# Exponentials and maxima placed ahead of the filler's evictions, row moves issued by SyncE

**Profile.** How to read it: one execution, slowest core, us unless ns; L and a number is a source line. 1 busy time by engine, 2 the same in 40 slices (tenths; PEclk the granted TensorE clock), 3 DMA queues, 4 the chain that set the end, 5 groups by cost and what they waited for, 6 DMA issues and landing times. The chain is left out here.

```text
span 2261.2 us, 30875 instructions
## 1 busy us (share of the span) xinstructions
PE 2015.1 (89%) x10858; PEld 1534.2 (68%) x10858; DVE 1043.0 (46%) x2158; ACT 713.6 (32%) x1350; POOL 468.7 (21%) x1044
## 2 busy tenths in 40 slices
PE   4988989888888982399999999999999999999995
PEld 3655555565555541377788788878888888888884
DVE  3555655565555533744454555534424333233243
ACT  2434444444444341143433344422111111111111
POOL 1223232332423232111101111000121120220212
PEclk9799999999999986599998999999999999999998
DMA  5133351615243221434443555443120230221202
GB/s 172 51 98 114 99 164 67 193 53 159 84 129 112 84 94 74 152 102 171 162 174 138 190 171 186 145 168 97 46 103 19 94 112 19 94 73 48 103 19 93
DMA packets 107018, 250.36 MB, mean 111 GB/s; under 512 B 10752, under 2 KB 25344, under 8 KB 99616
## 3 DMA queue, kind: packets, MB, share of 16 engines
q1 hardware_dynamic: 92064, 207.73, 26.9%
q0 software_dynamic: 11520, 37.76, 5.3%
q10 hardware_dynamic: 3328, 3.41, 0.7%
HBM read 165.76 MB, written 79.69 MB: 109 GB/s over the span
## 5 line engine op out<-in xcount | busy, mean ns | idle before, releaser
L1223 PE MATMUL ex_bank<-ex_xT,ex_gu 128*128 128x512 f32 (+14 forms) x1656 | 345.5, 367 | 5.0 <-DVE ex_xT L1257 5.0
L1223 PEld LDWEIGHTS ex_bank<-ex_xT,ex_gu 128*128 128x128 f32 (+1 forms) x1656 | 277.1, 183 | 69.3 <-DVE ex_xT L1257 5.4
L632 DVE TENSOR_REDUCE at_nmax<-at_bank 128x1 f32<-128x384 f32 (+3 forms) x512 | 229.7, 479 | 123.3 <-PE at_bank L407 122.9
L1273 DVE TENSOR_TENSOR sh_silu<-sh_silu,sh_bank 128x512 f32<-128x512 f32 x88 | 60.6, 688 | 457.6 <-ACT sh_silu L1266 451.0
L1223 PE MATMUL sh_bank<-sh_xT,sh_gate 128*128 128x512 f32 x1056 | 255.4, 391 | 6.8 <-DVE sh_dn L1679 5.2
L1235 PE MATMUL sh_bank<-sh_dn,sh_act 128*128 128x512 f32 x1056 | 254.3, 390 | 0.0
L1223 PE MATMUL sh_bank<-sh_xT,sh_up 128*128 128x512 f32 x1056 | 253.6, 389 | 0.0
L827 ACT ACTIVATE at_PT<-at_bank 128x512 f32<-128x512 f32 (+1 forms) x384 | 194.7, 515 | 175.8 <-PE at_bank L420 164.4
L1266 ACT ACTIVATE sh_silu<-sh_bank 128x512 f32<-128x512 f32 x88 | 52.7, 599 | 592.4 <-PE sh_bank L1223 547.0
L1223 PEld LDWEIGHTS sh_bank<-sh_xT,sh_gate 128*128 128x128 f32 x1056 | 199.0, 189 | 49.4 <-issue 8.1
L1235 PEld LDWEIGHTS sh_bank<-sh_dn,sh_act 128*128 128x128 f32 x1056 | 197.6, 188 | 43.7 <-DVE sh_act L1282 2.9
(11 more groups left out here) (227 smaller groups left out, 2581.6 us busy)
## 6 DMA issues: line engine op xcount, KB each, us to landing
ex_gu_in<-gu_in SPq DMA_DIRECT2D x23, 1408.0 KB, 9.2
at_Qs<-q_dram SPq DMA_DIRECT2D x96, 256.0 KB, 4.7
ys<-sh_yk SPq DMA_DIRECT2D x17, 1024.0 KB
q_dram<-at_q_h SPq DMA_DIRECT2D x64, 256.0 KB, 3.6
xnT<-at_xT SPq DMA_DIRECT2D x16, 1024.0 KB, 5.7
sh_xT<-xnT SPq DMA_DIRECT2D x16, 1024.0 KB
ex_dn_in<-dn_in SPq DMA_DIRECT2D x23, 512.0 KB, 9.6
at_x_in<-x_in SPq DMA_DIRECT2D x8, 1024.0 KB, 5.3
```

Source lines behind the costliest of these rows:

```text
L632: last = nc.vector.tensor_reduce(nmax[:, s % 2, i:i + 1], S_ps[u][:, col:col + (i + 1) * P], AX_X, ALU.max, negate=True)
L1223: last = self.nc.tensor.matmul(self.gate_up_ps[c % 2][which][0:m, 0:w], cols(i, k), self.xT[j][:, k, 0:w], start=(step == 0), stop=(step = ...
L1273: nc.vector.tensor_tensor(silu[c % 2][0:m, 0:w], silu[c % 2][0:m, 0:w], gate_up_ps[c % 2][1][0:m, 0:w], ALU.mult).then_inc(s["product"], 1)
```

**Old kernel.**

| | before |
|---|---|
| median of 3 runs | 2262.08 us (2256.04 to 2265.38) |
| the profiled execution's own time | 2262.99 us |
| its span | 2261.2 us |
| TensorE busy | 2015.1 us, 89% |
| VectorE busy | 1043.0 us, 46% |
| ScalarE busy | 713.6 us, 32% |
| GpSimd busy | 468.7 us, 21% |
| stretch 380 to 485 us: span, TensorE busy, granted clock | 105.00 us, 91.27 us, 0.98 |

**Reference program.**

```python
x = x + layernorm(attn(layernorm(x)))        # _L0_attn_ref
x = x + layernorm(moe(layernorm(x)))         # _L0_ffn_ref
# attn:
q = (x @ q_w.T + q_b).reshape(b, s, H, 32); k = x @ k_w.T + k_b; v = x @ v_w.T + v_b
scores = where(causal, -inf, einsum('bqhd,bkd->bhqk', q, k) / 32 ** 0.5)
out = einsum('bhqk,bkd->bqhd', softmax(scores), v).reshape(b, s, 512) @ o_w.T + o_b
```

**Patch.** On ScalarE and VectorE the third exponential and the third maximum of a step come ahead of the filler's first eviction, except in the steps in `PAIRED`, which keep the order of before. SyncE issues `move_k` and `move_row`, and its other transfers are placed at given steps of a turn. Two of the four normalizations into `xn2` go to step 0 of the next turn.

```diff
+        PAIRED = (1, 2, 9, 10)
 SyncE (the new turn; move_row and move_k are those of ScalarE, with sp for act):
             def turn(b):
-                ... (x_res, spill_q/move_q 3, xnT store, x_in, spill_q 0, x1 store, ..., xn store, move_q 2)
+                for s in range(H):
+                    if s == H - 1 and has(b + 1):
+                        sp.wait_ge(scores, 3 * H * (b + 1))
+                        move_k(b + 1, KsS, kS_moved)
+                    move_row(b, s)
+                    s == 0:  spill_q(b, 2)
+                    s == 1:  move_q(b, 2); spill_q(b, 3)
+                    s == 2:  wait shifted 3 * H * b; move_k(b, KsT, kT_moved); move_q(b, 3)
+                    s == 3:  wait xT2_lo; xnT_out stores (2 halves) and xn_out store of b - 2
+                    s == 6:  x_res load
+                    s == 11: x_in load of b + 2
+                    s == 13: spill_q(b + 1, 0)
+                    s == 14: move_q(b + 1, 0); spill_q(b + 1, 1); wait x1_ready; x1_out store of b - 1
+                    s == 15: move_q(b + 1, 1)
 VectorE:
-                    first_low(b, s)
-                    maximum(b, s, 2)
-                    norm_steps(b, s, 2)
-                    second_low(b, s)
+                    if s in PAIRED:
+                        first_low(b, s)
+                        maximum(b, s, 2)
+                        norm_steps(b, s, 2)
+                        second_low(b, s)
+                    else:
+                        maximum(b, s, 2)
+                        norm_steps(b, s, 2)
+                        first_low(b, s)
 ScalarE:
                     exponentials(b, s, 0)
-                    if s == 2 and has(b) and has(b - 1):
-                        act.wait_ge(shifted, 3 * H * b)
-                        move_k(b, KsT, kT_moved)
                     take_row(b, s)
                     high_mixed(b, s)
                     exponentials(b, s, 1)
-                    move_row(b, s)
-                    first_high(b, s)
-                    exponentials(b, s, 2)
-                    second_high(b, s)
-                    if s == H - 1 and has(b + 1):
-                        act.wait_ge(scores, 3 * H * (b + 1))
-                        move_k(b + 1, KsS, kS_moved)
+                    if s in PAIRED:
+                        first_high(b, s)
+                        exponentials(b, s, 2)
+                        second_high(b, s)
+                    else:
+                        exponentials(b, s, 2)
+                        first_high(b, s)
...
                     if s == H - 1 and has(b - 1):
                         act.wait_ge(xn2_moved, 16 * b)
-                        for i in range(QT):
+                        for i in range(2):
                             normalize(xn2, y, 2, b - 1, i, xn_ready)
+                    if s == 0 and has(b - 2):
+                        for i in range(2, QT):
+                            normalize(xn2, y, 2, b - 2, i, xn_ready)
```

More of the change, by code:

```diff
@@ L309, in spill_q, with move_k @@
                     sp.dma_start(q_dram[half, c], q_h[c % 2][half][:].bitcast(F32)).then_inc(q_spilled[c], 16)
+            def move_k(n, Ks, moved):
+                for at, half in ((0, 0), (1, 0), (2, 1)):
+                    sp.dma_start(Ks[HD * at:HD * at + HD, :].bitcast(F32),
+                                  vk_h[half][HD:2 * HD, :].bitcast(F32)).then_inc(moved, 16)
             def move_q(n, c):
@@ L320, in _ @@
             sp.dma_start(x_in[:], seq(x, 1)).then_inc(x_in_s, 16)
+            sp.wait_ge(qkv_lo, 1)
+            move_k(0, KsS, kS_moved)
+            move_k(0, KsT, kT_moved)
             spill_q(0, 0)
@@ L323, in _ @@
             move_q(0, 0)
-            spill_q(0, 2)
             move_q(0, 1)
-            move_q(0, 2)
             sp.wait_ge(w_split, 6)
-            def turn(b):
[L330 to L359, removed]
@@ new lines, in move_row @@
+            def move_row(b, s):
+                n, h = head(b, s, 1)
+                if has(n):
+                    sp.wait_ge(row_taken, H * n + h + 1)
+                    sp.dma_start(Qs[QK:QK + 1, h, :].bitcast(F32),
+                                 row[:, h % 2, :].bitcast(F32)).then_inc(row_moved[h % 2], 16)
+            def turn(b):
+                for s in range(H):
[3 more added lines that the diff above has]
+                    move_row(b, s)
+                    if s == 0 and has(b):
+                        spill_q(b, 2)
+                    if s == 1 and has(b):
+                        move_q(b, 2)
+                        spill_q(b, 3)
+                    if s == 2 and has(b):
+                        if has(b - 1):
+                            sp.wait_ge(shifted, 3 * H * b)
+                            move_k(b, KsT, kT_moved)
+                        move_q(b, 3)
+                    if s == 3 and has(b - 2):
+                        sp.wait_ge(xT2_lo, C * (b - 1))
+                        for half in range(2):
+                            sp.dma_start(xnT_out[bass.ds(b - 2, 1), half].rearrange("o p c t -> p (o c) t"),
+                                         xT[half][:].bitcast(F32)).then_inc(xnT_stored, 16)
+                        sp.dma_start(seq(xn_out, b - 2), xn2[:]).then_inc(xn2_moved, 16)
+                    if s == 6 and has(b - 1):
+                        if has(b - 2):
+                            sp.wait_ge(x1_ready, QT * (b - 1))
+                        sp.dma_start(x_res[:], seq(x, b - 1)).then_inc(x_res_s, 16)
+                    if s == 11 and has(b + 2):
+                        sp.wait_ge(xT1_ps, C * (b + 2))
+                        sp.dma_start(x_in[:], seq(x, b + 2)).then_inc(x_in_s, 16)
+                    if s == 13 and has(b + 1):
+                        spill_q(b + 1, 0)
+                    if s == 14:
+                        if has(b + 1):
+                            move_q(b + 1, 0)
+                            spill_q(b + 1, 1)
+                        if has(b - 1):
+                            sp.wait_ge(x1_ready, QT * b)
+                            sp.dma_start(seq(x1_out, b - 1), y[:]).then_inc(x1_stored, 16)
+                    if s == 15 and has(b + 1):
+                        move_q(b + 1, 1)
@@ L792, in high_weights @@
                 nc.scalar.activation(halves[0][:], staged, ACT.Copy).then_inc(w_hi, 1)
[L794 to L798, removed]
             high_weights(0)
@@ L811, in _ @@
             high_q(0, 1, bank[2])
-            move_k(0, KsS, kS_moved)
-            move_k(0, KsT, kT_moved)
             high_q(0, 2, bank[3])
@@ L838, in take_row @@
                     nc.scalar.activation(row[:, h % 2, :], AV_ps[0:QT, 0:P], ACT.Copy).then_inc(row_taken, 1)
[L840 to L845, removed]
             def first_high(b, s):
```

**Forecast.** The prediction took TensorE to bound the attention turns. From 2262 us it took 52 us for the maxima and PT and 6 us for KsS, and added 6 us for new waits: 2210 us, range 2182 to 2242.

**Effect.** The kernel now needs 3.1% less time.

The changed kernel took 2191.78 us (2188.88 to 2196.32) against 2263.73 us of the kernel before in the same sessions: ratio 0.9689, 95% interval 0.9658 to 0.9721, a gain of 72 us.

What follows compares the result with a forecast made beforehand.

Steps and rivals of the forecast that it cites:

- its waits for the maxima and for PT: Attention turns: waits of 38.4 and 23.8 us come from program order; nearly all should go, 52 us the likely part.
- The two waits: TensorE's waits for the maxima and PT in attention turns, added as 38.4 + 23.8 = 62.2 us, 52 us likely gained.
- Moving rows off ScalarE: Row moves taken off ScalarE: claimed to open slack and shorten no visible wait; no gain counted.
- of KsS's 16.6 us, 6 us are gained: KsS leaves when the last query scores are done, but joins the large transfers' queue; 6 us counted as gained.
- the common queue as its danger: Rows and keys behind large transfers, three stores in step 3: 80 us lost against 58, 2284 us; slower given 0.06.
- New waits behind SyncE's transfers: KsT in step 2 and rows after the three stores of step 3 wait behind SyncE's transfers: 6 us of loss.

**Why the time came out lower than the sum, and which steps were right.**

The main cause of the gain is VectorE's order: it takes the third maximum of a step ahead of its part in emptying the filler's bank (the filler is a projection that TensorE runs between the scores). With this order new and ScalarE's left as it was, the kernel took 2191.5 us, the time of the whole change (2191.8 us); without either new order it took 2237.6 us. So the maxima are worth 46 us by these times, and 42 us by the ratios to the kernel before in the same sessions (0.9703 and 0.9887). The second cause is what the change did besides the two orders: the moves on SyncE, its transfers at new places and two normalizations in a later step. Put in without the orders, this took the kernel from 2260.8 to 2237.6 us, 23 us.

- **TensorE bounds the attention turns, and its waits for the maxima and for PT (the exponentials, whose bank it needs back) are the price of program order.** Right. In the whole change the two waits fell from 62.2 to 19.4 us, by 43 us where the sum had 52. Both orders without the moves gained 54 us in time.
- **The two waits were added as two gains of their own.** This step failed in its parts. The exponentials ahead, with the moves in place and VectorE's order old, made the kernel 12 us slower (2249.3 against 2237.6 us): PT's wait of 22 us fell to 6.5 us, and the maxima's rose from 38 to 69 us. Both hang on one chain, filler, ScalarE's eviction, VectorE's low half, maximum. Taking away the earlier of two waits on a chain moves TensorE to the later one: an ordinary step kept its length, 5.88 us against 5.87 us. The loss itself comes from elsewhere. With the exponentials ahead GpSimd adds the residual while VectorE splits the keys, both run slower, and TensorE's wait in that step grew from some 1.84 us to as much as 3.66 us, 9 us over seven turns. With the maxima off that chain, the exponentials' order added nothing that could be measured: what it saved at PT came back in other waits, 9 us of it by the same collision.
- **Moving rows off ScalarE shortens no wait that could be seen; of KsS's 16.6 us, 6 us are gained.** Both sizes were wrong. KsS and KsT are copies of the keys that transfers bring at a turn's end and start. Without the new orders, the moves and what came along with them cut TensorE's wait for KsS to 3.2 us and for KsT from 5.4 to 1.2 us, took away 3.3 us of wait for ScalarE to read out the rows, and gained 23 us in all. Which of these 23 us the rows alone bring, and which the new places of the transfers or of the normalizations, was not tried. In the whole change KsS was back at 16.6 us. TensorE comes to the next sequence sooner, and the keys stand behind a 1 MB store of x1, the sum of input and attention: with that store issued behind them, KsS landed in 2.3 us instead of 4.1 us, its wait fell to 3.8 us and the time to 2172.3 us. The forecast named the common queue as its danger, but placed it at the wrong stores, those of step 3.
- **New waits behind SyncE's transfers cost 6 us.** They didn't come: KsT's wait fell from 5.4 to 1.5 us, and the row moves' from 0.8 to 0.6 us. A new wait came elsewhere: TensorE's wait for the normalized rows that ScalarE writes grew from 21.1 to 25.8 us.
- **What the sum left out: the clock.** TensorE's busy time fell by 31.8 us for the same instructions. In one turn before, it stood nearly idle for 4.1 us at the turn's end and then ran some 7 us at a granted 0.50; in one turn after, it stood 2.6 us and then ran some 3.4 us at 0.50. Five full turns had a mean granted clock of 0.962 before and 0.984 after. An estimate from these rows: (1 - 0.962) x 101 us less (1 - 0.984) x 91 us is 2.4 us a turn, about 17 us over seven turns. The new orders alone bring none of it: without the moves the whole run had a mean granted clock of 0.945 with them and 0.946 without, against 0.952 in the changed kernel. No run isolated the clock, and the other 15 us of the busy time stay open. This term alone nearly covers the 18 us between the forecast of 2210 us and the 2191.8 us measured; the errors in the terms above partly cancel, so that the forecast came as near as it did is in part luck.

The queue's part agrees with the Trainium skill, "DMA: Bandwidth & Descriptors", section "Queues, rings and completion order": each DMA engine takes the descriptors of one queue in ring order, and SyncE and ScalarE have a queue each. By that rule a small move joins the end of a large one's line; the trace agrees, with 4.1 us behind the store and 2.3 us ahead of it, though these two figures fit a shared load on the DMA engines as well.

**What to carry to other kernels.**

When two waits of one engine hang on the same chain, don't add them: ask which stands later on the chain and take that one out first; removing the earlier one alone bought nothing here. When an engine's work moves earlier, look at what it sets off on other engines: here GpSimd's adds moved onto VectorE's split. When an engine gets faster up to a boundary, look at the transfers that the next stage needs there, and issue them ahead of bulk stores in a shared queue. An idle stretch after which the granted clock falls, as behind the waits for keys here, costs more than its length.

**What the runs showed of the hardware.**

VectorE and GpSimd slowed each other. The cast of the keys took 0.42 us (median) in every kernel with ScalarE's old order, and 1.23 to 1.26 us (median) in the four kernels with the exponentials ahead. In each of these four it was slow in the four turns in which GpSimd's adds began before it. In two turns the adds began just behind its start: there the cast took 0.42 us, and the subtraction behind it 1.66 us (1.64 us in one kernel). In the first turn, which has no adds, the two took 0.42 and 0.68 to 0.69 us. GpSimd's four adds took 5.63 us beside the split and 5.01 us behind it. The Trainium skill, "SBUF — State Buffer", section "SBUF: two separate sides", tells of a port pair that the two engines share and that one instruction holds to its end; the durations agree with it. No run took the adds away, so the cause is read from these coincidences.

The issuing of a move depends on what was issued before it: the three moves of KsS took SyncE 2.97 to 3.38 us in the six turns of the changed kernel with the 1 MB store right ahead of them, and 1.82 to 1.83 us in its turn without it and in every turn of the kernel with the store behind them.
